# TensorE's loop over routed expert tiles, written out tile by tile

**Trace summary.** One profiled execution on the slowest core, in us unless ns is written; L12 is line 12 of the kernel. 1 busy time (PEld: TensorE's weight loads), 2 busy tenths in 40 slices (PEclk: granted clock), 3 DMA queues, 4 the chain that ended last, 5 costly groups with the idle time before them and its releaser, 6 DMA issues.

```text
span 693.0 us, 17476 instructions
## 1 busy us (share of the span) xinstructions
PE 531.0 (77%) x4961; PEld 378.7 (55%) x4962; DVE 501.1 (72%) x1117; ACT 341.4 (49%) x692; POOL 347.5 (50%) x301
## 2 busy tenths in 40 slices
PE   5849669997465647888699898998975989989800
PEld 3524224443122436574477787887863878878700
DVE  3977888764697987978856677676643788898723
ACT  4612222433695547475568566666653454444300
POOL 4425898000573330277875056566570576776720
PEclk9979879999798659999989999999997999999955
DMA  7921133403400000011262466665623654545159
GB/s 269 312 103 61 61 122 128 159 0 106 181 0 0 0 2 2 12 56 56 89 195 53 95 162 159 154 160 147 158 73 79 126 123 113 125 119 124 48 173 312
DMA packets 120268, 76.57 MB, mean 110 GB/s; under 512 B 53849, under 2 KB 111634, under 8 KB 120226
## 3 DMA queue, kind: packets, MB, share of 16 engines
q1 hardware_dynamic: 103490, 54.58, 29.8%
q0 software_dynamic: 8288, 17.33, 7.9%
q10 hardware_dynamic: 8448, 4.20, 2.0%
HBM read 33.44 MB, written 35.20 MB: 99 GB/s over the span
## 4 chain that ended last, share of the span: by engine, by line
PE 41%; issue 18%; DVE 9%; ACT 5%; DMA 5%; POOL 4%; ACTq 1%; SPq 0%; POOLq 0%; DVEq 0%
PE bank L1255 12%; PE bank L1256 12%; PE bank L1257 11%; DMA region<-rows_by_token 3%; PE bank L1392 2%; POOL misc L515 2%; DVE st L956 2%; ACT region L721 1%; DVE xres L951 1%; ACT region L671 1%; PE bank L1468 1%; PE bank L1355 1%; DMA region<-second_rows 1%; POOL rows_by_token L546 1%; ACT region L681 1%
## 5 line engine op out<-in xcount | busy, mean ns | idle before, releaser
L1255 PE MATMUL bank<-region 128*128 (+3 forms) x1288 | 306.5, 261 | 43.3 <-issue 12.9
L1256 PE MATMUL bank<-region 128*128 (+3 forms) x1288 | 310.0, 261 | 0.0
L1257 PE MATMUL bank<-region 128*128 (+3 forms) x1288 | 308.7, 259 | 0.0
L721 ACT ACTIVATE region<-bank,vec 128x256 f32<-128x256 f32 x312 | 127.1, 479 | 120.2 <-PE bank L1257 108.3
L1255 PEld LDWEIGHTS bank<-region 128*128 128x128 f16 (+1 forms) x1288 | 127.3, 99 | 79.8 <-issue 51.3
L1257 PEld LDWEIGHTS bank<-region 128*128 128x128 f16 (+1 forms) x1288 | 127.8, 99 | 29.3 <-issue 4.0
L1256 PEld LDWEIGHTS bank<-region 128*128 128x128 f16 (+1 forms) x1288 | 127.3, 99 | 28.2 <-issue 3.2
L1207 DVE TENSOR_TENSOR region<-region 128x512 f16<-128x512 f32 x156 | 108.0, 692 | 16.6 <-DVE region L1202 0.5
L546 POOL DMA_INDIRECT rows_by_token<-misc x78 | 87.6, 1122 | 54.5 <-DVE misc L1217 31.3
L537 POOL DMA_INDIRECT second_rows<-misc x78 | 77.7, 996 | 66.8 <-ACT misc L731 44.1
L1202 DVE CAST region<-region 128x512 f16<-128x512 f32 x156 | 72.6, 465 | 53.3 <-ACT region L721 52.0
(11 more groups left out here) (206 smaller groups left out, 826.5 us busy)
## 6 DMA issues: line engine op xcount, KB each, us to landing
misc<-first_rows SPq DMA_DIRECT2D x39, 136.0 KB
misc<-second_rows SPq DMA_DIRECT2D x39, 136.0 KB
weights_cut<-wprep SPq DMA_DIRECT2D x9, 512.0 KB, 3.0
region<-weights_cut SPq DMA_DIRECT2D x1, 4608.0 KB, 14.5
region<-in_adj SPq DMA_DIRECT2D x8, 512.0 KB, 7.4
xres<-in_x SPq DMA_DIRECT2D x8, 512.0 KB, 7.9
region<-rows_by_token SPq DMA_DIRECT2D x16, 256.0 KB, 7.1
result<-xres ACTq DMA_DIRECT2D x16, 256.0 KB, 6.1
```

Source lines behind the costliest of these rows:

```text
L721: nc.scalar.activation(h32[:, 2 * T * u + c * TR:2 * T * u + (c + 1) * TR], bank[2 * u + pair][:, c % 2 * TR:(c % 2 + 1) * TR], ACT.Gelu, ...
L1255: mm(o, lh, rh, start=start, stop=False)
L1256: mm(o, lh, rl, start=False, stop=False)
L1257: return mm(o, ll, rh, start=False, stop=stop)
```

**Timings so far.**

| | before |
|---|---|
| time, median of 3 runs | 696.19 us (693.57 to 697.67) |
| time of the profiled execution | 694.81 us |
| its span on the core | 693.0 us |
| TensorE matmul busy | 531.0 us (77%) |
| VectorE busy | 501.1 us (72%) |
| ScalarE busy | 341.4 us (49%) |
| GpSimd busy | 347.5 us (50%) |
| share of "issue" in the chain that ended last | 18% |
| share of TensorE in that chain | 41% |

**Computes.**

```python
x = x + gnn(layernorm(x), adj, ...)            # aggregation, two products, two batch norms
n = layernorm(x)
shared = gelu(n @ W1s + b1s) @ W2s + b2s       # D=128 -> F=512 -> D=128
topw, topi = top_k(softmax(n @ Wr), 2)         # 2 of E=8 experts, weights normalised
h = gelu(einsum('bsd,edf->bsef', n, W1p) + b1p)
priv = einsum('bsef,efd->bsed', h, W2p) + b2p
x = x + shared + sum over the two chosen experts of topw * priv
```

**Modification.** The four-tile loop in each phase becomes straight code for all 39 tiles. Every wait of the routed tiles is then against a constant. The six expert registers that were shifted each turn become two groups of six registers: while one group is in use, the other is loaded from `tile_e`, six numbers at a time, behind the second tile's down of each group. That is 13 loads for the 78 tiles, where the loop had 18 loads of four numbers, and six single loads ahead of each phase. The order of matmuls is kept.

```diff
-            experts = Experts(pe, RING4, 2)
-            experts.fetch_first(0)
+            experts = [[pe.alloc_register(f"expert{k}{n}") for n in range(GROUP)] for k in range(2)]
+
+            def fetch(k):
+                pe.load(experts[k % 2], tile_e[0:1, k * GROUP:(k + 1) * GROUP])
+
+            def expert(g):
+                return pe.snap(experts[g // GROUP % 2][g % GROUP], min_val=0, max_val=E - 1)
+
+            def up(g):
+                ph, i = divmod(g, TILES)
+                r = i % RING4
+                routed_up(g, r, i // RING4 + ph * len(range(r, TILES, RING4)), expert(g))
+
+            fetch(0)
             parted_down(1, NT - 1)
             pe.wait_ge(gelu_done, NSH + FC)
-            FULL = TILES // RING4
             for ph in range(PHASES):
-                def up(i, r, turn, number):
-                    routed_up(ph * TILES + i, r, turn + ph * len(range(r, TILES, RING4)), experts.of(number))
-
-                def down(i, r, number):
-                    routed_down(ph * TILES + i, r, experts.of(number))
-                if ph:
-                    experts.fetch_first(ph * TILES)
-                for i in range(2):
-                    up(i, i, 0, i)
+                first, end = ph * TILES, (ph + 1) * TILES
+                up(first)
+                up(first + 1)
                 if ph == 0:
                     pe.wait_ge(ffn_out, NT + RING)
-                with pe.Fori(0, FULL) as q:
-                    experts.fetch(ph * TILES + RING4 * q + RING4 + 2)
-                    for r in range(RING4):
-                        up(RING4 * q + r + 2, (r + 2) % RING4, q + (r + 2) // RING4, r + 2)
-                        down(RING4 * q + r, r, r)
-                    experts.shift()
-                for i in range(RING4 * FULL, TILES):
-                    if i + 2 < TILES:
-                        up(i + 2, (i + 2) % RING4, (i + 2) // RING4, i + 2 - RING4 * FULL)
-                    down(i, i % RING4, i - RING4 * FULL)
+                for g in range(first, end):
+                    if g + 2 < end:
+                        up(g + 2)
+                    routed_down(g, (g - first) % RING4, expert(g))
+                    if g % GROUP == 1 and g + GROUP < NR:
+                        fetch(g // GROUP + 1)
```

More of the change, by code:

```diff
@@ L45 @@
 WHOLE = 6
+GROUP = 6
 RCAP = TOK + TR
```

**Outcome.** New time over old: 0.9753, so faster.

The changed kernel takes 678.94 us (median of 4 runs, 676.86 to 680.32), the kernel before 696.23 us beside it: a ratio of 0.9753 with a 95% interval of 0.9714 to 0.9793, 17.3 us less. The profiled execution's span went from 693.0 to 676.8 us.

What follows compares the result with a forecast made beforehand. The prediction took TensorE to bound the routed phases: 33 us of turn loss, less 7 for loads, 7 for slow places and 6 for VectorE, left 13 us, so 696 - 13 = 683 us, range 670 to 695 us.

Steps and rivals of the forecast that it cites:

- TensorE sets the pace in the routed phases: Routed phases: TensorE was claimed to set the pace and to lose time at the turns of its loop.
- the turns of its loop hold some 33 us of loss: TensorE, routed phases: each turn loses about 1.86 us, some 33 us over the 18 turns of both phases.
- 12 loads give back 7 us: TensorE's straight code: 12 remaining loads, each at half of a turn's 1.17 us issue time, return 7 of the 33 us.
- written-out code has slow places of its own, 7 us: TensorE's straight code: slow places beyond those the turns already had cost 7 us, read from a down behind the loop.
- VectorE takes 6 us of the gain: Phase 1: VectorE follows closely, the pace can't fall much below 2.9 us a tile, so it takes 6 us.
- The sum: Path through both phases: some 19 us left on TensorE, less VectorE's part, gives 13 us; 696 - 13 = 683 us.
- The way to the other side: Routed tiles: straight code feeds TensorE too slowly, 31 us plus 14 us for loads, about 708 us; chance of slower 0.11.

**Why the prediction was right, and which of its terms were off.**

The main cause of the 17.3 us is that TensorE's instruction stream was held at fewer places and for less in sum. Before, each of 18 turns of the loop began with a load of four expert numbers into registers (1.0 to 1.4 us), all but the first of a phase behind the branch of the turn ahead, and cost 1.88 us beyond the matmuls (the mean of the 14 turns that can be read from start to start). After, 12 loads of six numbers cost 1.37 us each (the mean of 9). Over all places that is an estimated 33.8 us against 16.4 us. Read directly, the time from the first routed matmul to the last of the two phases fell from 254.83 to 239.67 us, 15.2 us of the 16.2 us by which the profiled span fell.

Both parts of the loop had a share. With the loop written out and all 18 loads kept the kernel took 685.2 us against 695.45 us of the kernel before, so 10.2 us of the gain come from the loop. The rest, about 7 us (the ratio goes from 0.9859 to 0.9753), comes with the loads of six: 18 places at 1.28 us, 23.0 us, became 12 places at 1.37 us, 16.4 us. With the loads these 7 us also take in the register moves of each turn, one instruction of some 0.13 us, that the change leaves out; the two weren't tried apart.

How branch and load work together: TensorE's sequencer, which reads its instructions, runs ahead of the matmuls, and that lead hides register instructions, a branch and the first part of a load. The lead at a load is the time from the load's start to the start of the last matmul issued ahead of it. Behind a branch it was 0.06 to 0.14 us, at the first loads of the two phases, where no branch stands, 0.65 and 0.40 us, with the loop written out 0.54 to 0.63 us (first loads of a phase left aside), and in the changed kernel 0.73 to 0.82 us. At 46 of the 48 loads in these three kernels TensorE's idle time is the load's length less this lead, plus 0.13 to 0.30 us: in before at 443.05 us, 1.38 - 0.14 us and an idle time of 1.45 us; in the changed kernel at 574.52 us, 0.90 - 0.80 us and 0.24 us. This agrees with the Trainium skill, Perfetto Trace Analysis, Sequencer Loop, by which engine instructions are pushed into a queue while control instructions run in the sequencer.

Once the lead is gone, the register instructions between the matmuls show as well: the first half of the next down takes some 1.15 us instead of 0.73. With the loop kept and no load in it, TensorE didn't stop at the branch at all and lost 0.49 to 0.54 us a turn, 0.44 us of it in this half; that kernel took 675.64 us. So a turn with branch and load lost 1.88 us, with the load alone 1.28 us and with the branch alone 0.49 to 0.54 us: the two nearly add up. With both, less of the load is hidden, but the slow half comes only once.

Point by point:

- That TensorE sets the pace in the routed phases and that the turns of its loop hold some 33 us of loss: right, an estimated 33.8 us by the 14 intervals.
- That 12 loads give back 7 us, at half of the 1.17 us of issue time each: too small. The 1.17 us, from 443.70 us on, hold no branch: in the trace of before it ended at 442.86 us, and the load ran from 443.05 to 444.43 us. A load place costs 1.37 us with the slow half behind it, some 16.4 us in all. Without any load in the routed tiles the straight code took 669.31 us, 9.6 us below the changed kernel, and it had then begun to wait for DMA and VectorE.
- That written-out code has slow places of its own, 7 us: this step failed. It was read from a slow down behind the loop's end, and that is not what straight code costs: written-out tiles pass at 2.76 us, 21 of them in a row where no load stands between them. Slow halves come where the lead is gone, behind a load, a branch or a wait for rows; those behind the loads are in the 1.37 us a load.
- That VectorE takes 6 us of the gain, as the pace can't fall much below 2.9 us a tile in phase 1: this step failed too. Between the loads of the changed kernel tiles of phase 1 pass at 2.76 us (downs begin at 601.32, 604.08 and 606.84), with VectorE busy 27.28 of 30 us. TensorE's waits for VectorE's cut went only from 0.7 to 1.3 us. Its estimated loss fell by 17.4 us and the time of the two routed phases by 15.2 us, so by this estimate all else took some 2 us of the gain. The other engines and DMA show when TensorE loses still less: with all of the estimated 33.8 us removed the kernel gained 26.1 us.
- The sum: 13 us were forecast and 17.3 us measured, 683 against 678.94 us, inside the range. What was taken off the 33 us, 7 + 7 + 6 = 20 us, came near to the 16.4 us that the loads still cost, but two of the three terms stood for something else than what happened. That the size came out was luck: the load was taken too small and the two others too large.
- The way to the other side, straight code that feeds TensorE too slowly at every tile, didn't occur; the instruction transfers rose only from 0.25 to 0.64 MB.

Shown by the runs are the size of the loop's part and that of the loads. That waits against register values cost nothing is read from one trace (tiles at 2.76 us inside the loop without loads). The lead is read from the start times of loads and matmuls; no kernel was built to vary it and nothing else.

**What to carry to other kernels.**

A load into registers in the middle of a matmul stream cost TensorE 1.3 to 1.4 us here, in stretches where it otherwise hardly stopped. So put it where the engine waits anyway, or take more values at once. When a wait names a releaser that had ended well before the wait did, look for a register load or a branch in front of the instruction. Branch, load and register arithmetic on one sequencer share one lead, so read their cost at the matmuls and not from their own lengths: here the load alone lost 1.28 us a turn, the branch alone 0.49 to 0.54 us, and both together 1.88 us.

**What the runs showed of the hardware.**

Loads of six numbers come in two lengths, by turns. The trace of the changed kernel has, for the loads inside the routed tiles, in order:

```
group   1     2     3     4     5     6     7     8     9    10    11    12
ns   1500  1043  1711  1042  1592  1040  1712   948  1482   903  1546   997
```

Groups 1, 3, 5, ... go into the second set of registers and begin 24 bytes beyond a multiple of 48 in the table; groups 2, 4, ... go into the first set and begin at a multiple of 48. Which of the two makes the difference wasn't tried. In the kernel before, loads of one number took 295 to 354 ns each (the first of all, 512 ns, left aside) and loads of four 997 to 1376 ns, so six at once are sometimes no dearer than four. The Trainium skill, Runtime: NRT & Kernel Launch, Instruction fetch mechanics, gives about 200 ns a register, even for bulk, for registers loaded from HBM. Here the table `tile_e` stands in SBUF: the loads of four, at 249 ns a register and more, lie above that figure, and those of six, at 151 to 285 ns, on both sides of it.

The Trainium skill, Runtime: NRT & Kernel Launch, Instruction fetch mechanics, also says that a taken branch to a target outside the fetched window stalls the engine. In the kernel with the loop and no load in it the branch took 0.215 us and the next register instruction followed 0.06 us behind it; no run here shows such a stall.
